# Expert choice from unscaled products, four-pair powers, tables that put 16 batches first, and a 480-element fill behind each return, in an attention and mixture-of-experts kernel

## The chip, the cores and the metric

One core of one Trainium2 chip. The metric is the device time of one execution, in microseconds (us). The median of three runs of the kernel before is 391.69 us (390.47 to 392.18).

## The reference

```python
# x: (32, 128, 128), ctx: (32, 77, 128); 16 heads of 8; 8 experts, 128 -> 512 -> 128, the best 2 of each token
x = x + attention(layernorm(x), ctx, ctx)      # softmax over the 77 context rows
z = layernorm(x)
proj = z @ Wp.T
gate_scores = l2norm(proj) @ l2norm(sim_matrix).T / temperature
top_v, top_i = top_k(gate_scores, 2)
comb = one_hot(top_i) * softmax(top_v)
out = x + sum over the two experts e of comb[e] * (gelu(z @ W1[e] + b1[e]) @ W2[e] + b2[e])
```

A row's division by its own norm doesn't change which two of its eight scores are the largest; it does change their difference, on which the softmax rests.

## The kernel before

All is in float32, with instructions and semaphores placed by hand on five engines: TensorE (PE), VectorE (DVE), ScalarE (ACT), GpSimd (POOL) and SyncE (SP), which starts most transfers.

**Attention stage.** The 32 batches of 128 tokens go in 16 pairs, J = 0 to 15, as a pipeline of steps in which the parts of several pairs are mixed in a written order. For a pair three steps back the experts are chosen: PE makes the projection and the eight products with the directions of sim_matrix (`gate`, L677); ACT sums the squares of the projection (`gated`, L1088) and copies the products (dots, L1092); POOL turns the sum into one over the norm with two small operations (`gate_power`, L506 and L509); DVE scales the products by it (`gates`, gv, L1434), finds the best two (`best`, L1441, `best_places`, L1448), their difference (L1451) and each token's place in its expert's list. POOL then writes the normalised rows to the lists in HBM, four indirect transfers (`scatter`, L457) a pair, with other work or a fill of an unused tile (`spread`, 416 elements, L527) between them.

DVE's order in a step holds, one behind the other: the maximum of the scores of a batch (L1339), gv, the subtraction of the maximum (L1349), top-8, and cxT (L1373), for which PE's projection of queries and PE's queries (L727) wait.

**Expert stage.** Each expert's list is cut into tiles of 128 rows, N_TILES = 71 at most. A table says which tile comes when. Its first part, for 41 tiles (FULL_TILES), is made from the counts of the first 24 batches (PART) in DVE's `tables(0, stage)`, at step 15 and behind it; its second, for the rest, in `tables(1, stage)` beside tiles 12 to 19. `counted` copies the counts. A tile is loaded by SP (`load_tile`, L394), turned by PE (L748), copied by DVE (xtT, L1705), multiplied up by PE (L755), given its bias by DVE (h, L1723), put through gelu by ACT (hT, L1176), multiplied down by PE (L766) and given its second bias by DVE (eo, L1699). ACT copies each tile's first weights (w1c, L1172). POOL returns the 128 rows of eo to each token's place in `results` in HBM, by an indirect transfer (`give_back`, L582), whose places (didx, L1686) DVE computes. Rings of 8 hold xt, didx and eo; DVE waits in `places` for the return 8 tiles back. Behind each return but the last few POOL fills 240 elements of an unused tile (pace, L586), and each return waits for the fill of two tiles before. The eight scatters of pairs 14 and 15 go between returns, every third tile from 7 to 28, each with a `spread` of 416 elements.

**Results.** When the first 55 tiles (PART_DONE) are back, SP loads the two results of each token, in chunks of 4 batches, chunks 0 to 5. DVE adds them to x2, weighted by p1 and p2, in `first_sum` and `second_sum` (L1616, L1621), one batch beside each of the last 11 tiles (EARLY); for chunks 3, 4 and half of 5 ACT weighs (`scaled`, L1306) and DVE adds in whole chunks (`wide_sum`, L1627). Chunk 6 is loaded when 63 tiles are back, chunk 7 when all are (`late_results`, L271). SUMMED is the order in which the chunks are summed. `steps` runs the middle tiles of each engine as a loop of 8, and the first and last ones written out.

## Time and profile before

| | |
|---|---|
| median of the runs | 391.69 us |
| the profiled execution | 392.16 us, its span 390.4 us |
| TensorE busy | 349.8 us (90%), granted clock 0.977 |
| VectorE busy | 307.2 us (79%) |
| ScalarE busy | 291.4 us (75%) |
| GpSimd busy | 251.2 us (64%) |
| DMA | 29.39 MB, 75 GB/s |

The span runs from the first to the last instruction of the profiled execution; its time has what lies around that too. PEld is TensorE's loading of weights, which overlaps PE. L numbers are lines of the kernel. In rows of the timeline, what stands in brackets is how long the engine had been idle and who released it. A row of the timeline can merge several instructions (x8).

### The profile page before, as it was taken

The page shows a single profiled execution, that of the slowest core. Times are in us where ns is not written, and L with a number is a line of the kernel's source. Part 1 is how long each engine was busy: PE and PEld are TensorE (multiplying, and loading weights), DVE is VectorE, ACT ScalarE, POOL GpSimd, SP SyncE. Part 2 cuts the span into 40 slices and gives each one's busy share as a digit, 9 for nine tenths or more (in the row PEclk, how much of TensorE's full clock was granted, in tenths as well). Part 3 has the DMA queues.
Part 4 walks back from the last instruction along what each step waited for, and adds up shares of the span by engine and source line. Part 5 has one row for each costly group of instructions (what it writes and reads, how often), then busy time and mean ns, then how long its engine had stood idle before and what let it go on. Part 6 is the DMA issues. An engine that isn't in the chain of part 4 may idle for free.

```text
span 390.4 us, 14080 instructions
## 1 busy us (share of the span) xinstructions
PE 349.8 (90%) x3585; PEld 293.2 (75%) x3586; DVE 307.2 (79%) x1042; ACT 291.4 (75%) x851; POOL 251.2 (64%) x415
## 2 busy tenths in 40 slices
PE   8899999999999999999988999778897999999950
PEld 4467777777777777777766989677797999989850
DVE  6778989999999999999899676565454566656887
ACT  4899999999999999999977564544454666655672
POOL 6532577777777777777664468566666566667560
PEclk9999999999999999999999999999989999999995
DMA  3122213331233101300002212122212122228817
GB/s 90 43 79 77 67 41 99 99 99 37 86 97 99 46 30 45 100 23 24 30 16 56 59 49 80 50 62 70 65 48 62 55 81 69 62 61 244 250 47 215
DMA packets 42601, 29.39 MB, mean 75 GB/s; under 512 B 5459, under 2 KB 39327, under 8 KB 42544
## 3 DMA queue, kind: packets, MB, share of 16 engines
q1 hardware_dynamic: 35792, 18.99, 18.3%
q0 software_dynamic: 4320, 8.53, 6.2%
q10 hardware_dynamic: 2432, 1.18, 1.0%
q8 instruction: 26, 0.43, 0.5%
q14 instruction: 31, 0.25, 0.2%
HBM read 17.53 MB, written 11.62 MB: 75 GB/s over the span
## 4 chain that ended last, share of the span: by engine, by line
PE 69%; DVE 15%; issue 8%; DVEq 2%; ACT 2%; another core or an unknown queue 1%; POOL 1%; POOLq 0%; ACTq 0%
PE ps_s L755 16%; PE ps_s L766 15%; PE ps_t L646 11%; PE ps_s L630 5%; PE ps_o L657 5%; PE ps_s L620 4%; DVE mx L1339 3%; PE ps_o L727 2%; PE ps_x L716 2%; PE ps_x L677 2%; PE ps_o L665 2%; PE ps_t L748 2%; PE ps_o L671 1%; DVE gv L1434 1%; DVE cxT L1373 1%
## 5 line engine op out<-in xcount | busy, mean ns | idle before, releaser
L582 POOL DMA_INDIRECT results<-eo,didx x71 | 69.6, 981 | 50.7 <-DVE didx L1686 26.6
L755 PE MATMUL ps_s<-xtT,w1c 128*128 128x128 f32 x568 | 78.8, 283 | 11.0 <-DVE xtT L1705 10.6
L755 PEld LDWEIGHTS ps_s<-xtT,w1c 128*128 128x128 f32 x568 | 70.6, 195 | 15.0 <-DVE xtT L1705 14.2
L457 POOL DMA_INDIRECT lists<-rows,slots x64 | 66.8, 1044 | 17.8 <-issue 15.3
L766 PE MATMUL ps_s<-w2s,hT 128*128 x568 | 77.6, 281 | 0.3 <-issue 0.3
L1074 ACT ACTIVATE pT<-ps_t 77x512 f32<-77x512 f32 x128 | 73.8, 593 | 1.7 <-PE ps_t L646 1.6
L646 PE MATMUL ps_t<-identf,pr 128*77 128x128 f32 x512 | 72.8, 275 | 0.9 <-ACT pT L1074 0.8
L1172 ACT ACTIVATE w1c<-w1s 128x512 f32 x71 | 44.7, 630 | 36.1 <-PE ps_s L755 21.0
L766 PEld LDWEIGHTS ps_s<-w2s,hT 128*128 128x128 f32 x568 | 70.7, 196 | 0.8 <-issue 0.5
L1723 DVE TENSOR_TENSOR h<-ps_s,b1T 128x512 f32<-128x512 f32 x71 | 49.0, 690 | 26.1 <-PE ps_s L755 13.1
L1176 ACT ACTIVATE hT<-h 128x512 f32<-128x512 f32 x71 | 44.7, 629 | 33.0 <-PE ps_s L766 17.1
L646 PEld LDWEIGHTS ps_t<-identf,pr 128*77 128x77 f32 x512 | 58.6, 147 | 7.5 <-issue 5.4
L1339 DVE TENSOR_REDUCE mx<-ps_s 128x8 f32<-128x616 f32 x64 | 48.1, 792 | 10.2 <-PE ps_s L630 10.2
L1699 DVE TENSOR_TENSOR eo<-ps_s,b2s 128x128 f32<-128x128 f32 x71 | 20.6, 290 | 31.4 <-PE ps_s L766 16.4
L1114 ACT ACTIVATE pr<-ps_s,mx 128x77 f32<-128x77 f32 x128 | 39.8, 329 | 1.1 <-DVE mx L1339 0.6
L1349 DVE TENSOR_TENSOR pr<-ps_s,mx 128x308 f32<-128x308 f32 (+1 forms) x64 | 39.9, 628 | 0.1
L657 PE MATMUL ps_o<-pT,vpad 77*32 77x128 f32 x1024 | 34.6, 276 | 4.0 <-ACT recT L1162 4.0
L1356 DVE TENSOR_REDUCE sums<-pr 128x12 f32<-128x924 f32 x32 | 35.3, 1102 | 0.0
L657 PEld LDWEIGHTS ps_o<-pT,vpad 77*32 77x32 f32 x1024 | 26.0, 109 | 10.6 <-ACT recT L1162 7.6
L520 POOL TENSOR_TENSOR kbd<-kT,headmask 128x616 f32<-128x616 f32 x16 | 19.4, 1214 | 17.0 <-ACT kT L1138 17.0
L1114 ACT ACTIVATION_READ_ACCUMULATOR pr<-ps_s,mx 128x1 f32 x128 | 26.9, 210 | 0.0
L630 PE MATMUL ps_s<-kbd,qT 32*128 32x308 f32 x256 | 25.6, 470 | 0.4 <-ACT qT L1156 0.4
(217 smaller groups left out, 609.7 us busy)
## 6 DMA issues: line engine op xcount, KB each, us to landing
xt<-lists SPq DMA_DIRECT2D x71, 66.0 KB
ys<-results SPq DMA_DIRECT2D x15, 256.0 KB, 3.6
xin<-in_x_dram SPq DMA_DIRECT2D x16, 128.0 KB
w1s<-in_L_ffn_W_dram SPq DMA_DIRECT2D x8, 256.0 KB
w2s<-in_L_ffn_W_dram SPq DMA_DIRECT2D x8, 256.0 KB
out_dram<-x SPq DMA_DIRECT2D x5, 256.0 KB
cin<-in_ctx_dram SPq DMA_DIRECT2D x16, 77.0 KB
results<-eo,didx POOLq DMA_INDIRECT x71
```

The costliest lines, as they stand in the source:

```text
L457: nc.gpsimd.indirect_dma_start(lists, bass.IndirectOffsetOnAxis(ap=slots[:, r, s * TOPK + k:s * TOPK + k + 1], axis=0), rows[:, r, s, k, : ...
L582: nc.gpsimd.indirect_dma_start(results, bass.IndirectOffsetOnAxis(ap=didx[:, r:r + 1], axis=0), eo[:, r, :], None, bounds_check=TOPK * NTO ...
L630: last = nc.tensor.matmul(ps_s[:, g, 0:HG * SK], qT[rws, r, s, :], kbd[rws, r, s, :, :].rearrange("p h k -> p (h k)"), start=False, stop=T ...
L646: last = nc.tensor.transpose(ps_t[0:SK, g % 2, j * P:(j + 1) * P], pr[:, s, g * HG + j, :], identf[:, :])
L657: last = nc.tensor.matmul(ps_o[g * QR:(g + 1) * QR, s * P:(s + 1) * P], vpad[0:SK, r, s * G + g, j * QR:(j + 1) * QR], pT[0:SK, g, j * P:( ...
L755: last = nc.tensor.matmul(ps_s[:, r, c * P:(c + 1) * P], w1c[:, r, c * P:(c + 1) * P], xtT[:, r, :], start=True, stop=True)
L766: last = nc.tensor.matmul(ps_s[:, 2 + r, 0:D], hT[:, r, c * P:(c + 1) * P], w2s[:, bass.ds(e + c * D, D)], start=(c == 0), stop=(c == FC - 1))
L1074: nc.scalar.activation(pT[0:SK, g, :], ps_t[0:SK, g % 2, :], ACT.Copy).then_inc(E[f"t{g}_ready"], 1)
L1114: last = nc.scalar.activation(pr[:, s, hd, :], ps_s[:, 3, (hd - HB) * SK:(hd - HB + 1) * SK], ACT.Exp, bias=mx[:, s, hd:hd + 1], accum_out ...
L1172: nc.scalar.activation(w1c[:, r, :], w1s[:, bass.ds(e, F)], ACT.Copy).then_inc(FE["w1c_ready"], 1)
L1339: nc.vector.tensor_reduce(grouped(mx[:, s, n * HG:(n + 2) * HG]), bank(n, 2), AX.X, ALU.max, negate=True).then_inc(E["maxA" if n == 0 else ...
L1723: nc.vector.tensor_tensor(h[:, r, :].rearrange("p (c t) -> p c t", c=FC), ps_s[:, r, :].rearrange("p (c t) -> p c t", c=FC), b1T[:, bass.d ...
```

## The change

1. *Choice.* `gates` goes; the best two are found in dots, unscaled. DVE multiplies the 24 (then 8) differences by one over the norm at the end (`differences`).
2. *Powers.* One over the norm is computed for four pairs at once, in steps 5, 9 and 13 and at tile 32; in the other steps POOL fills 800 elements there (`gap`). ACT waits no longer for it.
3. *Tables.* At step 11 the rows of the first 16 batches are counted too (`half_table`). The first table puts ahead the tiles that have these batches' rows, then the other full ones; it stays at 41 tiles. After HALF_DONE = 49 tiles all results of the first 16 batches are made.
4. *Results.* Chunks 0 to 3 are loaded from position 58 of SP's tile loop, when 49 tiles are back; chunks 4 and 5 from position 64, when 55 are. 17 batches are summed beside the last 17 tiles, no longer 11, and the rest in the order 4, 6, 5, 7.
5. *Fill.* The fill behind each return has 480 elements instead of 240, also behind the last ones (all but the very last). The `spread` fills stay at 416.

```diff
-    EARLY = 11
+    HALF = NB // 2
+    HALF_DONE = FULL_TILES + NE
+    POWERS = 4
+    EARLY = 17
-        SUMMED = (0, 1, 2, 3, 6, 4, 5, 7)
+        SUMMED = (0, 1, 2, 3, 4, 6, 5, 7)
...
-            late = PART_DONE + FRING + 1
+            late, later = HALF_DONE + FRING + 1, PART_DONE + FRING + 1
             steps(sp, load_tile, early, late - 1, early, late - 1, FRING)
-            all_returned(sp, PART_DONE)
-            for j in range(late, max(N_TILES, late + PART // CH)):
-                if j < N_TILES:
-                    load_tile(j, j)
-                if j < late + PART // CH:
+            all_returned(sp, HALF_DONE)
+            for j in range(late, N_TILES):
+                if j == later:
+                    all_returned(sp, PART_DONE)
+                load_tile(j, j)
+                if j - late < HALF // CH:
                     load_results(sp, j - late)
+                elif 0 <= j - later < (PART - HALF) // CH:
+                    load_results(sp, HALF // CH + j - later)
...
-            def gate_power(J, m):
-                r = m % 2
+            def gate_powers(J):
+                s = slice(2 * (J + 1 - POWERS), 2 * (J + 1))
                 after(pool, E["sq_ready"], J)
-                after(pool, E["rn_ready"], J - 1)
+                after(pool, E["rn_ready"], J // POWERS - 1)
                 settled(pool)
-                nc.gpsimd.tensor_scalar(n2c[:, :], n2[:, r, :], NORM_EPS2, 1.0, ALU.max, ALU.mult).then_inc(E["n2_ready"], 1)
-                after(pool, E["n2_ready"], J)
-                after(pool, E["gv_ready"], J - 2)
-                nc.gpsimd.tensor_tensor(rn[:, r, :], n2c[:, :], neghalf[:, :].to_broadcast([P, 2]), ALU.pow).then_inc(E["rn_ready"], 1)
+                nc.gpsimd.tensor_scalar(n2c[:, :], n2[:, s], NORM_EPS2, 1.0, ALU.max, ALU.mult).then_inc(E["n2_ready"], 1)
+                after(pool, E["n2_ready"], J // POWERS)
+                nc.gpsimd.tensor_tensor(rn[:, s], n2c[:, :], neghalf[:, :].to_broadcast([P, 2 * POWERS]), ALU.pow).then_inc(E["rn_ready"], 1)
...
+            def gap():
+                n = next(gaps)
+                if n > 1:
+                    pool.wait_ge(gapped, n - 1)
+                nc.gpsimd.memset(pace[:, 0:2, 0:400], 0.0).then_inc(gapped, 1)
...
-                if has(J, -2, NP - 1):
-                    gate_power(J - 2, m - 2)
+                if has(J, -2, NP - 1) and (J - 1) % POWERS == 0:
+                    gate_powers(J - 2)
+                if has(J, -3, NP - 1) and (J - 1) % POWERS:
+                    gap()
...
                 after_tile(pool, FE["didx_ready"], j)
+                after(pool, FE["paced"], j - 2, N_TILES - 1)
                 after_tile(pool, FE["eo_ready"], j)
-                after(pool, FE["paced"], j - 2, N_TILES - 5)
...
-                if not known(j) or j < N_TILES - 5:
-                    nc.gpsimd.memset(pace[:, m % 2, 0:240], 0.0).then_inc(FE["paced"], 1)
-                elif j == N_TILES - 2:
-                    nc.gpsimd.memset(pace[:, m % 2, 0:120], 0.0).then_inc(FE["paced"], 1)
+                if has(j, 1, N_TILES):
+                    nc.gpsimd.memset(pace[:, m % 2, 0:480], 0.0).then_inc(FE["paced"], 1)
...
-            steps(pool, give_back, 0, N_TILES - 1, LOOPED + 9, N_TILES - 6, FRING, between)
+            pool.wait_ge(gapped, next(gaps) - 1)
+            steps(pool, give_back, 0, N_TILES - 1, LOOPED + 17, N_TILES - 6, FRING, between)
...
-                if known(J - 0) and J - 0 == PART // 2 + 3:
-                    after_b(pe, E["subA"], 2 * (J - 0) - 1)
-                    count_rows(PART // 2 - 1, ps_s[:, 0, 512 - NE:512])
+                if J in (HALF // 2 + 3, PART // 2 + 3):
+                    after_b(pe, E["subA"], 2 * J - 1)
+                    count_rows(J - 4, ps_s[:, 0, 512 - NE:512])
...
-                after(act, E["rn_ready"], J - 2)
...
-                after(act, E["gv_ready"], J - 1)
+                after(act, E["idx_ready"], J - 1)
...
-            def gates(J, m):
+            def differences(part):
+                s = slice(0, PART) if part == 0 else slice(PART, NB)
+                dve.wait_ge(E["diff_ready"], PART // 2 if part == 0 else NP)
+                dve.wait_ge(E["rn_ready"], (PART if part == 0 else NB) // (2 * POWERS))
+                nc.vector.tensor_tensor(dn[:, s], diff[:, s], rn[:, s], ALU.mult).then_inc(E["dn_ready"], 1)
+
+            def best(J):
                 after(dve, E["dots_ready"], J)
-                after(dve, E["rn_ready"], J)
-                for s in range(2):
-                    last = nc.vector.tensor_scalar(gv[:, s, :], dots[:, s, :], rn[:, r, s:s + 1], MASKED, ALU.mult, ALU.max)
-                last.then_inc(E["gv_ready"], 1)
...
                 elif part == 0 and stage == 2:
-                    written(nc.vector.tensor_copy(edges[:, 0:2, :], tiles_i[:, 1, :, :]))
+                    written(nc.vector.tensor_tensor(tiles0[:, 0, :], half_tiles[:, :], tiles_i[:, 1, 0, :], ALU.min),
+                            nc.vector.tensor_copy(tiles0[:, 1, :], tiles_i[:, 1, 0, :]),
+                            nc.vector.tensor_copy(edges[:, 2, :], tiles_i[:, 1, 1, :]),
+                            nc.vector.tensor_tensor(todo[:, 0:NE], half_tiles[:, :], tiles_i[:, 1, 0, :], ALU.min))
                 elif part == 0 and stage == 3:
-                    written(nc.vector.tensor_tensor_scan(cum[:, 0:W], ones16[:, 0:W], now, 0.0, ALU.mult, ALU.add))
+                    written(nc.vector.tensor_tensor(todo[:, NE:W], tiles0[:, 1, :], tiles0[:, 0, :], ALU.subtract))
+                elif part == 0 and stage == 4:
+                    written(nc.vector.tensor_tensor_scan(cum[:, 0:W], ones16[:, 0:W], todo[:, 0:W], 0.0, ALU.mult, ALU.add))
...
+            def half_table(stage):
+                if stage == 0:
+                    dve.wait_ge(cnt_copied, 1)
+                    written(nc.vector.tensor_scalar(tiles_i[:, 0, 0, :], cnt[:, 0, :], float(P - 1), None, ALU.add))
+                    return
+                dve.wait_ge(tab_step, tab_steps[0])
+                if stage == 1:
+                    written(nc.vector.tensor_scalar(tiles_i[:, 1, 0, :], tiles_i[:, 0, 0, :], P.bit_length() - 1, None,
+                                                    ALU.arith_shift_right))
+                else:
+                    written(nc.vector.tensor_copy(half_tiles[:, :], tiles_i[:, 1, 0, :]))
...
             second_sum(EARLY - 1)
-            first_sum(EARLY)
-            second_sum(EARLY)
-            dve.wait_ge(weighted, 1)
-            wide_sum(3, 0)
-            dve.wait_ge(weighted, 2)
-            wide_sum(3, 1)
+            for b in range(EARLY, 5 * CH):
+                first_sum(b)
+                second_sum(b)
```

## Rows read from the trace of the kernel before

**Rows 1.** Windows: us, busy (instructions) of PE, PEld, DVE, ACT, POOL; clock, DMA.

```profile
65.00:90.00 25.00, 24.22 (x296) 18.72 (x294) 24.05 (x81) 23.75 (x84) 19.12 (x31) 1.00 0.28 86
280.00:305.00 25.00, 20.44 (x147) 19.70 (x146) 11.59 (x37) 11.86 (x19) 14.75 (x23) 0.86 0.19 55
305.00:320.00 15.00, 15.00 (x137) 15.00 (x137) 9.75 (x33) 9.87 (x17) 9.59 (x16) 1.00 0.24 66
```

**Rows 2.** Windows, VectorE's output of a tile (L1699) alone: us, busy (tiles), clock, DMA.

```profile
221.60:303.20 81.60, 9.30 (x32) 0.96 0.21 60
304.30:336.70 32.40, 4.95 (x17) 1.00 0.24 68
368.20:374.80 6.60, 1.14 (x4) 1.00 0.36 105
```

**Rows 3.** Waits: who waited for whom, us in all, times, longest.

```profile
PEld ps_s L755 <- DVE xtT L1705: 14.2, 15, 2.7
...
PEld ps_o L727 <- DVE cxT L1373: 4.4, 13, 0.7
```

**Rows 4.** Timeline, expert stage: start, us, engine, line, what (idle before and releaser).

```profile
227.94 0.98 POOL L582 DMA_INDIRECT results<-eo,didx  x1 [0.17 <-POOL pace L586]
...
233.51 1.06 PE L766 MATMUL ps_s<-w2s,hT 128*128 x8
...
234.53 0.98 POOL L582 DMA_INDIRECT results<-eo,didx  x1 [0.17 <-issue]
...
236.11 0.29 DVE L1699 TENSOR_TENSOR eo<-ps_s,b2s 128x128 f32<-128x128 f32 x1 [1.50 <-PE ps_s L766]
...
359.65 0.97 POOL L582 DMA_INDIRECT results<-eo,didx  x1 [0.17 <-issue]
```

**Rows 5.** Timeline, first and last of four close issues, and VectorE behind them.

```profile
240.47 0.97 POOL L582 DMA_INDIRECT results<-eo,didx  x1 [0.16 <-issue]
...
244.84 0.97 POOL L457 DMA_INDIRECT lists<-rows,slots  x1 [0.17 <-issue]
...
246.49 0.69 DVE L1723 TENSOR_TENSOR h<-ps_s,b1T 128x512 f32<-128x512 f32 x1 [3.73 <-remote]
```

**Rows 6.** Timeline, a return in the stretch that runs well, and VectorE behind it.

```profile
333.29 0.97 POOL L582 DMA_INDIRECT results<-eo,didx  x1 [0.40 <-POOL pace L586]
...
334.23 0.29 DVE L1699 TENSOR_TENSOR eo<-ps_s,b2s 128x128 f32<-128x128 f32 x1 [0.31 <-issue]
```

**Rows 7.** Lines L527 and L586, GpSimd's fills: ns least/median/most, first and last start.

```profile
L527 POOL MEMSET pace<- x13: 458/463/477, 191.4 to 294.3; 128x416 f32 x13
...
L586 POOL MEMSET pace<- x66: 312/319/368, 225.9 to 372.0; 128x240 f32 x66
```

**Rows 8.** Chain of waits in an attention step, and the timeline's row ahead of L727.

```profile
78.71 0.35 DVE gv L1434 x2
...
80.37 0.70 PE ps_o L727 x2
...
79.27 1.04 PE L646 MATMUL ps_t<-identf,pr 128*77 128x128 f32 x8
```

**Rows 9.** Timeline, a small operation of the first table.

```profile
199.15 0.15 DVE L1525 TENSOR_SCALAR tiles_i<-tiles_i 128x16 int32<-128x16 int32 x1
```

**Rows 10.** Timeline of the end, and the loads of results (KB each, us to landing).

```profile
372.04 0.34 DVE L1616 SCALAR_TENSOR_TENSOR x<-ys,p,x 128x128 f32<-128x128 f32 x1
...
378.68 1.31 POOL L582 DMA_INDIRECT results<-eo,didx  x1 [0.17 <-issue]
...
381.27 0.36 SPq L271 DMA_DIRECT2D ys<-results  x1
...
385.93 1.13 DVE L1616 SCALAR_TENSOR_TENSOR x<-ys,p,x 128x128 f32<-128x128 f32 x4
...
ys<-results SPq DMA_DIRECT2D x15, 256.0 KB, 3.6
...
ys<-results ACTq DMA_DIRECT2D x1, 256.0 KB, 4.0
```

More of the change, by code:

```diff
@@ L211, in xattn_moe_kernel @@
         warm = sb("warm", [P, 2])
-        pace = sb("pace", [P, 6, 416])
+        pace = sb("pace", [P, 6, 480])
         ps_s = est.enter_context(nc.psum_tensor("ps_s", [P, 4, 512], f32))
@@ L412, in _ @@
             late_results(sp, 0)
-            for c in (EARLY // CH, 3, 6):
+            for c in (4, 6):
                 store(sp, c)
@@ L522, in keys_by_head @@
                                         ).then_inc(E["kbd_ready"], 1)
+            gaps = itertools.count(1)
+            def gap():
[3 more added lines that the diff above has]
+                nc.gpsimd.memset(pace[:, 0:2, 0:400], 0.0).then_inc(gapped, 1)
             def spread(n):
@@ L526, in spread @@
                     pool.wait_ge(spaced, n - 3)
-                nc.gpsimd.memset(pace[:, 2 + n % 4, :], 0.0).then_inc(spaced, 1)
+                nc.gpsimd.memset(pace[:, 2 + n % 4, 0:416], 0.0).then_inc(spaced, 1)
             def step(J, m):
@@ L1447, in best_places @@
                 for s in range(2):
-                    last = nc.vector.max_index(idx8[:, s, :], top8[:, s, :], gv[:, s, :])
+                    last = nc.vector.max_index(idx8[:, s, :], top8[:, s, :], dots[:, s, :])
                 last.then_inc(E["idx_ready"], 1)
@@ L1505, in tables @@
                     if part == 0:
-                        dve.wait_ge(cnt_copied, 1)
+                        dve.wait_ge(cnt_copied, 2)
                     else:
-                        dve.wait_ge(cnt_done, 3)
-                        dve.wait_ge(cnt_copied, 2)
+                        dve.wait_ge(cnt_done, 4)
+                        dve.wait_ge(cnt_copied, 3)
                 else:
                     dve.wait_ge(tab_step, tab_steps[0])
-                W = NE if part == 0 else PARTS * NE
+                W = PARTS[part] * NE
                 def twice(ap):
                     return ap.rearrange("p a e -> p (a e)")[:, 0:W]
-                now = edges[:, 0, :] if part == 0 else edges[:, 1:1 + PARTS, :].rearrange("p a e -> p (a e)")
+                now = (tiles0[:, :, :] if part == 0 else edges[:, 1:1 + PARTS[1], :]).rearrange("p a e -> p (a e)")
                 if part == 0 and stage == 0:
-                    written(nc.vector.tensor_copy(tiles_i[:, 0, 0, :], cnt0[:, :]),
-                            nc.vector.tensor_scalar(tiles_i[:, 0, 1, :], cnt0[:, :], float(P - 1), None, ALU.add),
-                            nc.vector.scalar_tensor_tensor(starts[:, 1, 0, :], cnt0[:, :], -float(P), list_base[:, 0, :],
-                                                           ALU.add, ALU.add))
+                    written(nc.vector.tensor_copy(tiles_i[:, 0, 0, :], cnt[:, 1, :]),
+                            nc.vector.tensor_scalar(tiles_i[:, 0, 1, :], cnt[:, 1, :], float(P - 1), None, ALU.add),
+                            nc.vector.scalar_tensor_tensor(starts[:, 1, 0:2, :], cnt[:, 1, :].unsqueeze(1).to_broadcast([P, 2, NE]),
+                                                           -float(P), list_base[:, 0:2, :], ALU.add, ALU.add))
                 elif part == 0 and stage == 1:
@@ L1554, in tables @@
                     if part == 0:
-                        written(nc.vector.tensor_scalar(upto[:, 0:NE], ahead[:, 0:NE], float(FULL_TILES), 0.0, ALU.add, ALU.max))
+                        written(nc.vector.scalar_tensor_tensor(upto[:, :], ahead[:, NE:W], float(FULL_TILES), tiles0[:, 0, :], ALU.add, ALU.max))
                 elif stage == HEADS[part] + 2:
@@ L1563, in tables @@
                                                     oh_t[:, 0:W].unsqueeze(1).to_broadcast([P, 3, W]), ALU.mult))
+                    if part == 0:
+                        written(nc.vector.tensor_tensor(edges[:, 1, :], half_tiles[:, :], edges[:, 0, :], ALU.max))
                 elif stage == HEADS[part] + 4:
@@ L1681, in beside @@
                     table_rows(1)
+                elif j == 53:
+                    differences(1)
             def places(j, m):
@@ L1744, in step @@
                     tables(0, 10)
-                if has(J, -3, NP - 1):
-                    gates(J - 3, m - 3)
                 if known(J) and J == PART // 2 + 3 + 1:
@@ L1782, in step @@
                     maximum(J, 0, 0)
-                if known(J - 0) and J - 0 == PART // 2 + 3:
-                    counted()
+                if J in (HALF // 2 + 3, PART // 2 + 3):
+                    counted(0 if J == HALF // 2 + 3 else 1)
                 if has(J, 0):
@@ L1905, in _ @@
             dve.wait_ge(p_step, 6)
-            for c in SUMMED[4:]:
+            for c in SUMMED[5:]:
                 after_y(dve, c)
-                if c == 4:
-                    dve.wait_ge(weighted, 3)
+                if c == 5:
+                    dve.wait_ge(weighted, 1)
                     wide_sum(c, 0)
-                    dve.wait_ge(weighted, 4)
-                    wide_sum(c, 1)
-                elif c == 5:
-                    for b in range(c * CH, (c + 1) * CH):
-                        first_sum(b)
-                    dve.wait_ge(weighted, 5)
+                    dve.wait_ge(weighted, 2)
                     wide_sum(c, 1)
```

125 lines of the change are left out of this document (63 added, 62 removed).

## The prediction

> **What bounds it now.** I read the windows first. In the attention stage three engines are nearly full at once: TensorE 24.2 of 25 us, VectorE 24.1, ScalarE 23.8 [rows 1]. TensorE is the bound there, and has only 0.8 us idle in 25 us, which hold some two pair steps. The expert stage is different. Where it runs well, TensorE is busy for all of 15 us [rows 1], and 17 tiles take 32.4 us, 1.91 each; but the first 32 tiles take 81.6 us, 2.55 each [rows 2]. So some 20 us are lost among the first 32 tiles, and the question is to what.
>
> The list of waits says how TensorE loses it: 14.2 us in 15 waits for VectorE's copy of the turned tokens, L1705 [rows 3]. But VectorE is idle half of that stage [rows 1], so it is late because it was itself held. The timeline shows by what. TensorE's down product, 1.06 us long, starts at 233.51 and so ends at 234.57; VectorE, idle, takes its result only at 236.11, with TensorE named as the releaser, while TensorE goes on with the next tile [rows 4]. Between lies a return of results by GpSimd that starts at 234.53, 1.46 us behind the one before. Four issues in a row (240.47, 241.92, 243.38, 244.84, rows 5 have the first and the last) do it on a larger scale: VectorE sits idle 3.73 us until 246.49, 0.7 us after the last of them ends [rows 5]. I counted 24 indirect issues that start within 1.50 us of the one before and aren't the kernel's last two; the first is at 227.94, the last at 359.65 [rows 4]. Nearly all have such a hold of 1.3 to 1.5 us behind their start. In contrast the return at 333.29 starts 1.69 us behind its neighbour, and VectorE waits 0.31 us there, like anywhere else [rows 6]. In the well running stretch no spacing is under 1.60. It feeds itself: a hold makes VectorE late, then two or three outputs come quickly, GpSimd returns them at its closest spacing, and that makes the next hold.
>
> **The change, part by part.** *The fill behind a return.* 240 elements take 319 ns and 416 take 463 [rows 7], 0.82 ns an element, so 480 take 516. The closest spacing goes from 1.46 to 0.97 + 0.52 + 0.17 = 1.66 us. No back-to-back issue at that spacing is in the trace. Its neighbours are 1.59 to 1.61, where some are held and some not (a scatter's filler has 416 elements, and the issue behind it such a spacing), and 1.69, not held [rows 6]. From below the gain is nothing; from above it is all 14.2 us of waits [rows 3], plus the slow clock: between 280 and 305 the granted clock was 0.86 on average, so part of the time was at 1.2 GHz instead of 2.4 [rows 1], among waits of up to 2.7 us [rows 3]: 0.14 x 25 = 3.5 us. I take nearly the upper end, since 1.66 is nearest to 1.69, and give back 2.0 us for the scatters of the last two pairs: their own filler stays at 416 elements, so eight spacings stay at about 1.6 and perhaps half are held. **-15.7 us.**
>
> GpSimd's own load grows: tiles 7 to 28 carry eight scatters, so 22 returns and 8 scatters take 22 x 1.66 + 8 x 1.60 = 49.3 us, while TensorE needs 22 x 1.91 = 42.0. It falls 7.3 us behind. Cover: the ring of 8 outputs, 15.3 us at this pace, less the usual 1.1 us from output to return and about 2.6 for the landing (378.68 to 381.27 at the end, rows 10) leaves 11.6. So it costs nothing, and is made good at 0.25 us a tile afterwards. If that cover went, VectorE would wait in L1686. By the Trainium skill's page "GPSIMD Engine Reference" (section 3.1, 1.03 cycles an element, with 1.2 GHz from section 1) the 240 more elements would take 0.206 us against 0.197 from the rows, and the lag would be 7.5 us: the same sum.
>
> *Gates.* In the chain of waits gv (L1434, 0.35 us for its two instructions) stands ahead of VectorE's subtraction, its top-8 and cxT, and TensorE's queries (L727) wait for the last of these [rows 8]. Without gv cxT could come 0.35 us earlier; but TensorE's transposes ahead of L727 run from 79.27 for 1.04 us, to 80.31, and L727 starts at 80.37 [rows 8]: it would soon be its own bound. Bounds: nothing, and 4.4 us, TensorE's whole wait there [rows 3]. I take 0.17 us, half the mean wait, for 13 steps: **-2.2 us**. GpSimd's two small operations become, in three steps of four, one fill of 800 elements, 0.78 us by the rate above, hidden: GpSimd is busy 19.1 of 25 us [rows 1]. Waits removed are off the path; dots now waits for idx_ready of the pair before, a step old.
>
> *Tables.* Step 11 gets a count, its copy and three small operations. A small one takes some 0.15 us [rows 9], so +0.6. The table of the first 41 tiles gets five more operations and one more dependent stage, in the chain that lets tile 0 begin, where VectorE is full: +0.8, between 0.3 and 1.6. Wider operands (16 or 32 for 8 or 24) cost nothing visible. Together **+1.4 us**. The order of the first 41 tiles changes, not their number.
>
> *Results.* Chunks 0 to 3 are loaded 6 tiles earlier and summed from tile 54 instead of 60, beside tiles that leave VectorE idle (where VectorE alone sets the pace, a summed tile takes 6.6 / 4 = 1.65 us against TensorE's 1.91 [rows 2]). It waits for tile 48's return, some 5 us late by the lag, and a load of 3.6 to 4.0 us [rows 10]: about 9 us, against 10.5 until tile 54. Behind the last output VectorE has about 2.3 us less to do before chunk 7. But the last return starts two spacings of 1.66 behind the third last, at 379.3 by the old clock instead of 378.68, and chunk 7 then lands near 385.9, where its sums begin now at 385.93 [rows 10]. Old: VectorE and the landing tie; new: the landing alone. **-0.1 us**, between -2 and +0.6.
>
> Sum: -15.7 - 2.2 + 1.4 - 0.1 = -16.6 us. The profiled execution took 392.16 (span 390.4 and 1.76 around it), so 375.6; the median is 0.47 below that execution: **375.1 us**.
>
> **The rivals.** *Holds stay in part.* In a chain of 20 returns without a gap 1.66 may add up to too little, as 1.59 did in places. Half of the 17.7 us stays: 391.7 - 8.9 - 0.9 = 382. For it: GpSimd will have such chains from tile 7 on. Against: spacing is above every held one.
>
> *The holds stay whole, each longer (slower).* If what holds the signals is GpSimd issuing without a pause, and not the spacing, each of the 24 close issues is held still, and its chain is 0.20 us longer: +4.7, against -0.9 elsewhere: 395.5. It decides if a spacing of 1.66 is held like 1.46; the quiet stretch with 1.6 to 1.9 speaks against.
>
> *GpSimd becomes the bound.* If a wait early on or a loop's edge (3.5 us between the returns before and after 336) brings the lag over 11.6 us, VectorE waits at didx for each tile until 28: the lag's excess, 3 to 5 us: 379.
>
> *The longer fill shuts VectorE out.* Each sum shares its time with a fill; if the fill held it up by its whole 0.52 us, a summed tile would take 2.17, 0.26 over TensorE, and 17 of them 4.4 us more: 379.5. But the sum at 372.04, which shares its time with a fill that starts with it, takes 0.34 us [rows 10], no more than others. The Trainium skill's "SBUF — State Buffer" (section "Who interferes with whom") has the lock, and exempts a GpSimd instruction that only writes; by it this rival is nothing.
>
> *It does nothing to the stage.* Tile loads or the results' own transfers turn out to be late next: 391.
>
> **How the numbers follow.** Forecast 0.58 (its own range 369 to 380), holds in part 0.20, GpSimd bound 0.07, fill shuts out 0.03, nothing 0.05, slower 0.07. Faster is 0.58 + 0.20 + 0.07 + 0.03 = 0.88. What a measurement of this kernel can tell from no change is 0.5%, 2 us. The low end takes all waits, the clock and the tail: -17.7 - 4.4 + 0.9 - 2 = -23.2, 368; the high end goes past the partial case to 386, where 5.7 us of gain are left, and leaves out "nothing" and "slower", 0.12.
>
> **What would show it.** Right: returns never closer than 1.6 us; the 15 waits of L755 for L1705 down to a few; the first 32 tiles at 2.1 us or less each; granted clock 1.00 throughout; cxT earlier in a step; the step at about 12.3 us; GpSimd behind but nobody waiting at L1686; chunk 7 landing last. Wrong: idle gaps of VectorE of 1.3 us or more behind close returns; VectorE's didx waiting for a return; a first sum that waits for chunk 0.

## The result, and the profile after

The changed kernel takes 386.59 us (median of 10 runs, 384.25 to 387.20) against 391.93 of the kernel before (10 runs beside it): ratio 0.985, 95% interval 0.982 to 0.988. It is faster by 5.3 us. The forecast was 375.1, and 386.59 lies just outside its range (368 to 386). The profiled execution took 387.73 us (span 385.9). Where one execution of a kernel ran slower than its others at a lower granted clock (one of e2 and one of e9), the ratios below leave it out.

VectorE's output of a tile splits the span into three. The rows give its first and last start, for the kernel before and for the changed one:

```profile
L1699 DVE TENSOR_TENSOR eo<-ps_s,b2s x71: 274/291/292, 221.6 to 377.3; 128x128 f32<-128x128 f32 x71
```

```profile
L1728 DVE TENSOR_TENSOR eo<-ps_s,b2s x71: 274/291/293, 230.3 to 372.8; 128x128 f32<-128x128 f32 x71
```

From the first to the last output the stage fell from 155.7 to 142.5 us: -13.2, where I forecast -15.7. Behind the last output the kernel takes 13.1 us, before and after. But the first output comes 8.6 us **later** (by the two timelines 230.25 for 221.63), where I forecast 0.8 sooner. That is what ate the gain.

**The expert stage.** Windows of the changed kernel (us; busy time and instructions of PE, PEld, DVE, ACT, POOL; clock; DMA), to be read beside [rows 1]; then its waits, beside [rows 3], and its fills, beside [rows 7]:

```profile
65.00:90.00 25.00, 23.84 (x288) 18.40 (x292) 24.17 (x78) 23.13 (x82) 18.36 (x28) 1.00 0.26 80
265.00:290.00 25.00, 23.30 (x199) 22.23 (x197) 15.53 (x58) 14.12 (x23) 22.53 (x31) 1.00 0.26 72
305.00:320.00 15.00, 14.33 (x128) 14.09 (x128) 9.16 (x29) 9.35 (x16) 12.28 (x18) 1.00 0.25 71
```

```profile
DVE h L1752 <- PE ps_s L773: 10.6, 23, 1.0
POOL results L600 <- DVE didx L1715: 9.6, 12, 2.3
PEld ps_s L773 <- DVE xtT L1734: 2.2, 4, 0.9
```

```profile
L604 POOL MEMSET pace<- x70: 512/519/573, 234.5 to 374.2; 128x480 f32 x70
L538 POOL MEMSET pace<- x10: 778/783/790, 51.6 to 208.5; 128x800 f32 x10
```

The weight load waited 14.2 us in 15 waits for the turned tokens; now it waits 2.2 in 4. The granted clock is 1.00 in all three windows, where it was 0.86 in the slow part of the stage. The fills take what the sum said, 0.52 and 0.78 us. The longest time from a tile's output to its return is 3.6 us, where 1.2 is usual: GpSimd falls 2.4 us behind and not the 7.3 of the forecast, and VectorE never waits for a return.

The holds of TensorE's signals have not gone, though. Timeline of the changed kernel (start, us, engine, line, what; in brackets the idle time before and its releaser):

```profile
250.03 0.97 POOL L600 DMA_INDIRECT results<-eo,didx  x1 [0.16 <-issue]
...
251.69 0.97 POOL L600 DMA_INDIRECT results<-eo,didx  x1 [0.17 <-issue]
...
252.43 1.09 PE L784 MATMUL ps_s<-w2s,hT 128*128 x8
...
253.34 0.97 POOL L466 DMA_INDIRECT lists<-rows,slots  x1 [0.17 <-issue]
253.37 0.69 DVE L1752 TENSOR_TENSOR h<-ps_s,b1T 128x512 f32<-128x512 f32 x1 [0.92 <-PE ps_s L773]
```

These issues stand 1.65 us apart. TensorE goes on to its next product at 252.43, so the up product is done at about that time; VectorE still idles 0.92 us, until 253.37, behind the issue at 251.69. The longest such wait for the up product is 1.0 now and was 2.5 us. By a rough count in the two timelines VectorE idles 0.5 us or more for a finished product behind 14 of the 26 closest issues before (1.35 to 1.50 us apart) and behind 18 of 56 now (1.59 to 1.69 us apart). So the spacing of 1.65 leaves holds, fewer and shorter; that they no longer grow into one another is my reading and not shown.

**The attention stage.** One step, from the reciprocals L1373 to the next. Rows of the changed kernel:

```profile
101.68 0.35 DVE L1373 RECIPROCAL rec<-sums 128x32 f32<-128x32 f32 x1
101.71 1.01 POOL L466 DMA_INDIRECT lists<-rows,slots  x1 [0.16 <-issue]
101.95 0.18 DVE L1426 BATCH_NORM_AGGREGATE mv<-st 128x2 f32<-128x6 f32 x2
102.07 1.58 DVE L1378 COPY recx<-rec 128x256 f32<-128x256 f32 x1
102.72 0.78 POOL L538 MEMSET pace<- 128x800 f32 x1
...
103.80 0.41 PE L751 MATMUL ps_o<-identf,recx 128*128 128x128 f32 x2 [0.73 <-DVE recx L1378]
...
104.25 0.38 ACT L1179 ACTIVATE recT<-ps_o 128x256 f32<-128x256 f32 x1 [0.97 <-PE ps_o L751]
...
115.50 0.35 DVE L1373 RECIPROCAL rec<-sums 128x32 f32<-128x32 f32 x1
```

and the same place in the kernel before:

```profile
100.70 0.35 DVE L1361 RECIPROCAL rec<-sums 128x32 f32<-128x32 f32 x1
100.72 1.01 POOL L457 DMA_INDIRECT lists<-rows,slots  x1 [0.16 <-issue]
...
101.09 0.29 DVE L1366 COPY recx<-rec 128x256 f32<-128x256 f32 x1
...
113.14 0.35 DVE L1361 RECIPROCAL rec<-sums 128x32 f32<-128x32 f32 x1
```

VectorE's copy `recx` starts 0.37 us behind the scatter's start in both. Before, it takes 0.29 us. Now it takes 1.58 and ends at 103.65, 0.15 us after GpSimd's gap fill of 800 elements (102.72 + 0.78 = 103.50). TensorE idles 0.73 us for it and ScalarE 0.97. The step is 13.82 us long instead of 12.44. Four copies of the sixteen are like this (1.56 to 1.59 us), and exactly the steps behind them last 13.79 to 14.01 us. In each the fill is recorded 0.63 to 0.65 us behind the copy's start; a copy that starts 1.02 us ahead of a fill (at 89.54) takes 0.33, and one that starts 0.30 us behind a fill's start (at 156.31) ends 0.16 us after the fill. Steps with `gate_powers` in place of the fill last 12.35 to 12.36. Three more long steps stand where the tables are made: 14.25 (the half table, from 141.67), 14.45 and 14.25 (the last two).

My theory from here (L): GpSimd's gap fill keeps VectorE's copy from finishing until it is over. Main rival (O): the steps are longer by the new order of the work. For the stage, theory S: the spacing alone brought the 13 us; rival (W): the new order of the waits did.

### The profile page after: what moved, and what is told of

Its sections match the earlier page's. It is cut to its first block, busy times and chain, and to the rows that moved or that the text cites. A ratio compares the mean times of both kernels' runs of the same rounds, so it can differ in the third digit from the quotient of the medians.

```text
span 385.9 us, 13959 instructions
## 1 busy us (share of the span) xinstructions
PE 345.9 (90%) x3586; PEld 288.9 (75%) x3587; DVE 317.4 (82%) x1030; ACT 288.4 (75%) x839; POOL 265.9 (69%) x405
## 4 chain that ended last, share of the span: by engine, by line
PE 60%; DVE 21%; issue 9%; ACT 3%; DVEq 2%; DMA 2%; POOL 2%; another core or an unknown queue 0%; POOLq 0%; ACTq 0%
PE ps_s L773 15%; PE ps_s L784 13%; PE ps_t L664 9%; PE ps_o L675 7%; PE ps_s L648 3%; DVE sums L1368 3%; DVE mx L1351 3%; PE ps_s L638 3%; DVE rows L1436 2%; PE ps_t L766 2%; DVE pr L1361 1%; DVE recx L1378 1%; PE ps_o L751 1%; ACT recT L1179 1%; PE ps_x L695 1%
## 5 line engine op out<-in xcount | busy, mean ns | idle before, releaser
L773 PE MATMUL ps_s<-xtT,w1c 128*128 128x128 f32 x568 | 76.4, 277 | 2.4 <-DVE xtT L1734 1.2
L466 POOL DMA_INDIRECT lists<-rows,slots x64 | 65.2, 1019 | 17.4 <-issue 15.2
L664 PE MATMUL ps_t<-identf,pr 128*77 128x128 f32 x512 | 73.6, 276 | 3.3 <-ACT pT L1092 1.7
L784 PE MATMUL ps_s<-w2s,hT 128*128 x568 | 76.1, 277 | 0.0
L773 PEld LDWEIGHTS ps_s<-xtT,w1c 128*128 128x128 f32 x568 | 69.0, 192 | 4.5 <-DVE xtT L1734 2.2
L784 PEld LDWEIGHTS ps_s<-w2s,hT 128*128 128x128 f32 x568 | 69.0, 192 | 0.4 <-issue 0.2
L604 POOL MEMSET pace<- 128x480 f32 x70 | 36.6, 523 | 0.0
L505 POOL TENSOR_SCALAR ve<-mv 128x2 f32<-128x2 f32 x16 | 3.1, 192 | 43.8 <-DVE mv L1409 37.4
L528 POOL TENSOR_TENSOR kbd<-kT,headmask 128x616 f32<-128x616 f32 x16 | 19.5, 1217 | 16.6 <-ACT kT L1155 16.5
```

The source lines that it names most:

```text
L466: nc.gpsimd.indirect_dma_start(lists, bass.IndirectOffsetOnAxis(ap=slots[:, r, s * TOPK + k:s * TOPK + k + 1], axis=0), rows[:, r, s, k, : ...
L664: last = nc.tensor.transpose(ps_t[0:SK, g % 2, j * P:(j + 1) * P], pr[:, s, g * HG + j, :], identf[:, :])
L773: last = nc.tensor.matmul(ps_s[:, r, c * P:(c + 1) * P], w1c[:, r, c * P:(c + 1) * P], xtT[:, r, :], start=True, stop=True)
L784: last = nc.tensor.matmul(ps_s[:, 2 + r, 0:D], hT[:, r, c * P:(c + 1) * P], w2s[:, bass.ds(e + c * D, D)], start=(c == 0), stop=(c == FC - 1))
```

## The experiments

All times are given as a ratio to the kernel before on the same chip where chips differ; it took 392.0 us beside the first eight experiments, 395.5 beside e9 and the two e10, 392.8 beside the last.

**e1: small instructions for the gap fill.**

```diff
-                nc.gpsimd.memset(pace[:, 0:2, 0:400], 0.0).then_inc(gapped, 1)
+                nc.gpsimd.tensor_scalar(pace[:, 0, 0:2], neghalf..., NORM_EPS2, 1.0, ALU.max, ALU.mult).then_inc(gapped, 1)
+                pool.wait_ge(gapped, 2 * n - 1)
+                nc.gpsimd.tensor_tensor(pace[:, 1, 0:2], pace[:, 0, 0:2], neghalf..., ALU.pow).then_inc(gapped, 1)
```

> The changed kernel with each gap fill of 800 elements replaced by the pair of small GpSimd instructions that stood there before (a tensor_scalar and a pow of 128x2, on scratch data). Theory L (the fill keeps VectorE's copy L1378 from finishing until it is over, 1.58 us instead of 0.29): the copy is back at 0.29 in every step, the steps of 13.8 to 14.3 us fall to 12.35 as those without a fill are now, and the first expert output comes 8 to 9 us sooner than at 230.25; time 376 to 379. Rival O (the steps are longer for another cause: the gate work moved, unscaled products, the new order of the scatters): steps stay at 13.8 to 14.3, time 385 to 388. Rival H (GpSimd's returns hold up TensorE's signals after the pow, as in the kernel before): steps between 12.4 and 13, time 379 to 382.

Operands are shortened in the excerpt. 379.63 us (379.02 to 380.67), ratio 0.968 [0.963, 0.972], 7.0 us under the changed kernel. The same place in this kernel:

```profile
100.60 0.35 DVE L1377 RECIPROCAL rec<-sums 128x32 f32<-128x32 f32 x1
100.62 1.01 POOL L466 DMA_INDIRECT lists<-rows,slots  x1 [0.16 <-issue]
100.87 0.18 DVE L1430 BATCH_NORM_AGGREGATE mv<-st 128x2 f32<-128x6 f32 x2
100.99 0.29 DVE L1382 COPY recx<-rec 128x256 f32<-128x256 f32 x1
...
101.71 0.24 POOL L538 TENSOR_SCALAR pace<-neghalf 128x2 f32<-128x2 f32 x1
...
113.07 0.35 DVE L1377 RECIPROCAL rec<-sums 128x32 f32<-128x32 f32 x1
```

Same scatter, same moment, and the copy is done in 0.29 us; the step takes 12.47. First output at 224.6, last at 365.9. Of theory L the copy holds: in no step does it take more than 0.46 us but one (0.71, beside a scatter). The sizes do not: the first output comes 5.6 us sooner and not 8 to 9, the steps of 13.8 to 14.0 fall to 12.2 to 13.0, not all to 12.35, and the time is 0.6 above its range. The three steps at the tables stay long (14.56, 13.83, 14.68). Rival O is out. Rival H, a hold behind the pow, foresaw 379 to 382 and steps of 12.4 to 13, and isn't excluded as a small part of it.

**e3: the gap fill stays, the copy gets two inputs.**

```diff
-                nc.vector.tensor_copy(recx..., rec[:, :]...)
+                nc.vector.tensor_tensor(recx..., rec[:, :]..., rec[:, :]..., ALU.max)
```

> The changed kernel with its gap fills, but the copy L1378 written as a tensor_tensor of two inputs (the maximum of rec and rec: same values). Theory L in its narrow form (only the form with one input is kept waiting by the fill): the instruction takes 0.4 to 0.5 us in all steps, the steps fall to 12.5 to 12.6, time 378 to 381. Wide form (any VectorE instruction on SBUF alone that meets the fill is kept waiting, as sel L1471 with its two inputs seems to be, 357 ns on average against 180 before): it still takes up to 1.6 us and the time stays at 385 to 388. Rival O: the instruction is short and the steps stay long, 385 to 388.

380.71 us (380.51 to 381.62), ratio 0.971 [0.967, 0.976]; first output at 223.8.

```profile
99.73 0.35 DVE L1373 RECIPROCAL rec<-sums 128x32 f32<-128x32 f32 x1
99.75 1.01 POOL L466 DMA_INDIRECT lists<-rows,slots  x1 [0.16 <-issue]
...
100.12 0.43 DVE L1378 TENSOR_TENSOR recx<-rec 128x256 f32<-128x256 f32 x1
...
100.77 0.78 POOL L538 MEMSET pace<- 128x800 f32 x1
...
101.05 0.20 PEld L751 LDWEIGHTS ps_o<-identf,recx 128*128 128x128 f32 x2 [0.42 <-issue]
```

The fill is as long as before and at the same place, and now nobody waits for it: the instruction takes 0.43 us. So the meeting of this copy with this fill is worth 230.25 - 223.8 = 6.4 of the 8.6 us. The Trainium skill's "SBUF — State Buffer" (section "Who interferes with whom") says that a copy in its two-port mode contends with GpSimd for a shared pair of ports, which whichever of the two issues first holds for its whole instruction, while an instruction with two SBUF inputs contends only with a GpSimd instruction that reads SBUF. On which form waits for the fill, the traces of the changed kernel (1.58 us) and of e3 (0.43) agree. On who comes first they do not by the recorded starts: the copy's is 0.65 us ahead of the fill's, and still the copy waits. Nor does every meeting with GpSimd cost: in e1 the copy runs within the scatter (100.62 to 101.63) and takes 0.29.

**e2: no gap at all.**

```diff
-                nc.gpsimd.memset(pace[:, 0:2, 0:400], 0.0).then_inc(gapped, 1)
```

> The changed kernel without any gap fill and with nothing in its place, so that two scatters of a step stand directly behind each other. Theory L: the copy L1378 is at 0.29 us throughout. What the gap was put there against then shows: scatters about 1.1 us apart, TensorE's signals up to 1.4 us late once in a step. If that falls where nobody waits, the steps are 12.3 to 12.5 and the time 376 to 379; if it falls on the chain, 13.0 to 13.7 and 380 to 387. Rival O: steps stay at 13.8 to 14.3 with or without the fill, and the time stays at 385 to 388.

388.39 us (386.10 to 389.01) without the profiled execution, which took 394.25; ratio 0.989 [0.983, 0.995]. The copy is at 0.29 to 0.34 us where a gap fill stood, as L said, but the time is 1.4 us over what I had allowed for a hold on the chain. In the profiled execution steps are up to 15.0 us long (17.5 at the tables). A hold in it:

```profile
89.81 1.01 POOL L466 DMA_INDIRECT lists<-rows,slots  x1 [0.16 <-issue]
...
90.84 0.44 PE L748 MATMUL ps_o<-identf,recx 128*128 128x128 f32 x2
91.13 0.96 POOL L466 DMA_INDIRECT lists<-rows,slots  x1 [0.30 <-issue]
92.57 0.39 ACT L1176 ACTIVATE recT<-ps_o 128x256 f32<-128x256 f32 x1 [1.45 <-PE ps_o L748]
```

TensorE's product ends at 91.28 and ScalarE learns of it at 92.57: a hold, behind a scatter 1.32 us after its neighbour. Something must stand between the scatters: this kernel is 8.8 us slower than the one with the small pair. How many such holds make up the 8.8 us was not counted, as the one profile is of an execution that took longer than the others.

**e4: 240 elements behind each return again.**

```diff
-                    nc.gpsimd.memset(pace[:, m % 2, 0:480], 0.0).then_inc(FE["paced"], 1)
+                    nc.gpsimd.memset(pace[:, m % 2, 0:240], 0.0).then_inc(FE["paced"], 1)
```

> The changed kernel with the fill behind each return at 240 elements again instead of 480, nothing else. Theory S (the spacing of the returns is what took 13.2 us out of the expert stage, since TensorE's signals are no longer late): the stage from the first to the last expert output goes back from 142.5 to 154 to 156 us, waits of the weight load L773 for xtT come back by the dozen us, and the time is 398 to 400. Rival W (the other order of GpSimd's two waits ahead of a return, or the fewer small instructions in the stage, brought it): the stage stays under 145 and the time under 389.

404.21 us (400.38 to 405.34), ratio 1.028 [1.021, 1.034], 4 us over the range of S. The weight load L773 waits 14.0 us in 14 waits for xtT again. The stage takes 161.2 us (229.8 to 391.0), 18.7 more than with 480 elements: in the changed kernel the longer fill is worth more than the 13.2 us between the two kernels. It is 5.5 us longer than in the kernel before with the same fill; which other part of the change costs these was not taken apart.

**e5: the kernel before with this one part.**

```diff
-                after(pool, FE["paced"], j - 2, N_TILES - 5)
+                after(pool, FE["paced"], j - 2, N_TILES - 1)
...
-                if not known(j) or j < N_TILES - 5:
-                    nc.gpsimd.memset(pace[:, m % 2, 0:240], 0.0).then_inc(FE["paced"], 1)
...
+                if has(j, 1, N_TILES):
+                    nc.gpsimd.memset(pace[:, m % 2, 0:480], 0.0).then_inc(FE["paced"], 1)
```

> The kernel before with one part of the change: the fill behind each return at 480 elements up to the last but one, GpSimd's two waits ahead of a return in their old order. Theory S (spacing of the returns alone): from the first to the last expert output 142 to 144 us instead of 155.7, the part ahead of it as before (first output at 221 to 222), time 377.5 to 380.5. Rival W (the new order of the waits, or the absence of the gates, has a share in it): the stage takes 146 us or more and the time is over 382.

378.87 us (377.73 to 379.77), ratio 0.968 [0.963, 0.974].

```profile
L1697 DVE TENSOR_TENSOR eo<-ps_s,b2s x71: 275/292/294, 221.0 to 362.7; 128x128 f32<-128x128 f32 x71
```

141.7 us for the stage, the rest as before. The weight load's waits for xtT are 2.4 us in 6. Theory S holds against W, as the waits ahead of a return are in their old order here, and this one part alone is better than the whole change by 7.7 us.

**e6 and e9: what the gate pair is worth.** e6 is e3 with two `tensor_scalar` of 128x8 back ahead of the maxima. e9 is e5 with the unscaled choice alone: no gate pair, the small power instructions once a step, tables as before.

```diff
+                for s in range(2):
+                    nc.vector.tensor_scalar(gv[:, s, :], dots[:, s, :], neghalf[:, :], MASKED, ALU.mult, ALU.max)
```

```diff
-                if has(J, -3, NP - 1):
-                    gates(J - 3, m - 3)
...
-                    last = nc.vector.max(top8[:, s, :], gv[:, s, :])
+                    last = nc.vector.max(top8[:, s, :], dots[:, s, :])
```

> The changed kernel with the two-input form of the copy, and with the pair of small VectorE instructions of the gates back at the place of the maxima (their result goes to scratch). My forecast priced taking the pair away at 2.2 us in all. If that was right, the steps of 12.35 us are 12.5 and more and the time is 382 to 384. Rival N (VectorE was not the bound where the pair stood): the steps stay at 12.35 to 12.4 and the time stays within 1 us of the kernel without the pair, 379 to 381.5.

> The kernel before with the fill of 480 elements behind the returns and one more part of the change: best experts from the unscaled products, without VectorE's gate pair, the small power instructions kept once a step where they were, no gap fill, the tables as before. My forecast priced the gate pair at 2.2 us: by it the steps of 12.44 us fall to 12.2 to 12.3, the first expert output comes at 218.5 to 219.5 and the time is 376 to 377.5, against 378.87 with the pair. Rival N (another engine sets the step, so that VectorE's saved time becomes idle time): steps stay at 12.3 to 12.45, first output at 220.3 to 221.3, time 378 to 379.5. Against the changed kernel with small instructions in place of the gap fills (379.63) it also shows what the half tables and the power of four pairs at once are worth: the forecast had them at a cost of 1.4 us, the traces so far suggest 2 to 3.

e6: 384.30 us, ratio 0.982 [0.978, 0.987], first output at 226.8, 3.0 us later than in e3. Put back, the pair costs what I had forecast, and more. But e9, which takes it out of the kernel before, gains nothing: ratio 0.974 [0.971, 0.978] against 0.968 [0.963, 0.974] of e5, first output at 223.4 against 221.0, steps still 12.3 to 12.8 and 13.2 and 14.1 at the end. On the same chip as e9 two kernels with the pair have their first output at 221.5 and 221.6. The intervals of the two ratios touch, so a loss in the whole time isn't shown; that there is no gain of 2.2 us is. Rival N had foreseen that there is none, but a first output at 220.3 to 221.3 and not at 223.4. e9 also changes what ScalarE waits for (idx_ready of the pair before) and adds `differences`; why the steps at its end get longer I can't tell.

**e7, e10: other lengths of the fill.** e7 is e3 with 640 elements; the e10 are e5 with 400 and 560.

```diff
-                    nc.gpsimd.memset(pace[:, m % 2, 0:480], 0.0).then_inc(FE["paced"], 1)
+                    nc.gpsimd.memset(pace[:, m % 2, 0:640], 0.0).then_inc(FE["paced"], 1)
```

> The changed kernel with the two-input form of the copy, and the fill behind each return at 640 elements instead of 480 (by the rows of the 416 and 480 fills about 0.67 us instead of 0.52). If the returns are still so close at 480 that TensorE's signals come late, the expert stage falls from 142.3 us to 138 to 141 and the time to 376 to 379. If GpSimd is the bound of the stage by now (scatter 0.98, fill 0.67, 0.12 between them: 1.8 us against 2.0 us of a tile), it stays within 1 us of 142.3 or grows, time 380 to 384.

> The kernel before with 400 elements in the fill behind each return. With 240 the stage of the expert outputs takes 155.7 us and with 480 141.7. If TensorE's signals are late only when two returns are closer than some spacing, the gain comes at once past it: at 400 (0.44 us, returns at least 1.56 us apart) either nearly all of it is there, time 378 to 381, or half or less, 385 to 391. I expect the latter, as the close returns of the kernel before had spacings up to 1.57.

> The kernel before with 560 elements in the fill behind each return (about 0.6 us, returns at least 1.72 us apart). 640 elements were 1.6 us worse than 480 in the stage on the changed kernel. If what the longer spacing still brings in prompt signals is more than what GpSimd's longer work costs, 376.5 to 378.5; if the best is already passed, 379 to 382.

e7: 383.64 us, ratio 0.980 [0.974, 0.986]. e10 with 400: 388.27, ratio 0.984 [0.981, 0.988], 151.5 us for the stage (221.6 to 373.1). With 560: 377.50, ratio 0.954 [0.951, 0.958], 140.4 us (221.5 to 361.9), **the fastest of all kernels here**. From 240 over 400, 480 to 560 elements back-to-back returns are some 1.46, 1.59, 1.65 and 1.72 us apart, and TensorE's weight load waits 14.2, 10.9, 2.4 and 0.8 us for the turned tokens: these waits fall most between 400 and 480. The times don't show such a step: beside the kernel before on the same chip they are 1.6, 3.2 and 4.6% shorter. The stages of 155.7 and 141.7 us (240, 480) can't be set beside 151.5 and 140.4 (400, 560), as the chip of the latter runs the kernel before 3.5 us slower; on it, from 400 to 560, the stage falls by 11.1 us. Why 640 loses, its timeline shows:

```profile
333.45 0.97 POOL L600 DMA_INDIRECT results<-eo,didx  x1 [0.17 <-issue]
...
335.23 0.97 POOL L600 DMA_INDIRECT results<-eo,didx  x1 [0.17 <-issue]
336.54 0.35 DVE L1645 SCALAR_TENSOR_TENSOR x<-ys,p,x 128x128 f32<-128x128 f32 x1 [6.92 <-DMA ys<-results]
...
337.53 0.63 ACT L1193 ACTIVATE hT<-h 128x512 f32<-128x512 f32 x1 [6.95 <-PE ps_s L784]
```

VectorE stands 6.92 us at the first sum, because the results it sums are returned too late: GpSimd runs at 1.78 us a return and is behind, and this kernel sums six tiles earlier than the one before. Between 288 and 320 TensorE had been busy all the time. Whether 640 would lose in the kernel before, which sums later, was not run.

**e8 and e11: the tables, and who is kept waiting.** The cast L1628 of the half table, 8 elements, takes 0.95 us in e3. e8 is e3 with this cast and two of the first table written with two inputs. e11 is e8 with two scratch instructions of 8 float32 elements ahead of L1628's:

```diff
-                    written(nc.vector.tensor_copy(half_tiles[:, :], tiles_i[:, 1, 0, :]))
+                    nc.vector.tensor_tensor(probe[:, 0:NE], fill[:, 0:NE], list_base[:, 0, :], ALU.max)
+                    nc.vector.tensor_copy(probe[:, NE:2 * NE], list_base[:, 1, :])
+                    written(nc.vector.tensor_tensor(half_tiles[:, :], fill[:, 0:NE], tiles_i[:, 1, 0, :], ALU.max))
```

> The changed kernel with the two-input form of the copy, and the three casts from whole numbers in the tables (L1628 of the half table, 0.95 us for 8 elements; two in the first table, 1.02 and 0.96 us) written as a maximum with a column of zeros, of two inputs. Theory L, narrow form (one input, kept waiting by GpSimd's instruction; two inputs, not): all three fall to 0.15 to 0.2 us, the step of the half table falls from 14.25 to 13.3 to 13.6 us, and the time is 1 to 2 us under that of the copy alone, 378 to 380. Wide form (an instruction behind a kept-waiting one, or with data of other types, waits too): they still take 0.7 to 1.0 us, the step stays at 14.25, time 380 to 381.

> The kernel of the table casts with two more instructions of 8 elements straight ahead of the one at L1628, where GpSimd's 1.2 us instruction for the keys runs: first a maximum of two float32 inputs, then a copy of float32, both to scratch. In the run before, the first VectorE instruction at this place took 0.94 us and ended with GpSimd's. If any instruction with all its operands in SBUF is kept waiting, the maximum takes 0.8 to 0.9 us and the two behind it 0.15. If float32 with two inputs is free, the maximum takes 0.15 and the copy of float32 0.7 to 0.9. If only what has whole numbers (or bf16) in it waits, both are short and the third takes 0.7 or more.

e8: 380.46 us, ratio 0.972 [0.967, 0.976]; nothing gained, the half table's step stays at 14.25. Two of its three instructions did become short, though. These stand at the gap fill of the first table, in e3 and then in e8:

```profile
201.70 1.02 DVE L1539 CAST tiles<-tiles_i 128x8 f32<-128x8 int32 x1
...
201.91 0.78 POOL L538 MEMSET pace<- 128x800 f32 x1
```

```profile
202.10 0.15 DVE L1539 TENSOR_TENSOR tiles<-fill,tiles_i 128x8 f32<-128x8 f32 x1
...
202.31 0.78 POOL L538 MEMSET pace<- 128x800 f32 x1
```

The other cast falls from 0.96 to 0.15 us likewise, and the step is no shorter for it: what bounds it was not found. L1628's stays at 0.94 us with two inputs. e11:

```profile
149.09 1.21 POOL L529 TENSOR_TENSOR kbd<-kT,headmask 128x616 f32<-128x616 f32 x1 [0.49 <-ACT kT L1156]
149.38 0.95 DVE L1629 TENSOR_TENSOR probe<-fill,list_base 128x8 f32<-128x8 f32 x1
150.25 0.16 DVE L1630 COPY probe<-list_base 128x8 f32<-128x8 f32 x1
150.33 0.15 DVE L1631 TENSOR_TENSOR half_tiles<-fill,tiles_i 128x8 f32<-128x8 f32 x1
```

The first instruction waits for GpSimd's `kbd` (149.09 + 1.21 = 150.30; 149.38 + 0.95 = 150.33) although it has two float32 inputs; those behind it are short. At this place a cast (e3) and two-input instructions (e8, e11) all wait. So my narrow form, two inputs are free, fell. A two-input instruction was free of the fill (e3, e8), which only writes, and is not free of `kbd`, which reads. By the rule of the Trainium skill's page told under e3, the trace agrees.

## Why the prediction was wrong, step by step

*The fill behind a return, -15.7.* Between the two kernels the stage fell by 13.2; the fill alone brought 14.0 in the kernel before (e5) and 18.7 in the changed one (e4), of which other parts of the change took 5.5 back. The size was nearly right, the reason half: I took a spacing of 1.66 us to be free of holds, and a third of the issues near that spacing still have one. The one return at 1.69 [rows 6] was too little to rest on, and "nearly all" of the close issues was too much: by the rough count it was about half. What is measured is that TensorE's weight loads no longer wait (2.2 us for 14.2). The rival in which the holds stay whole and only get longer is out. What the scatters' own filler at 416 costs was not tested; behind the ten issues at its spacing, 1.59 and 1.60 us, seven have a hold. That GpSimd falls behind without cost held at 480, with 2.4 us where I had 7.3, since a tile took 2.1 us and not 1.91; at 640 the price came where I had said a wrong forecast would show, at a first sum that waits for its results.

*GpSimd's two small operations become one fill, "hidden: GpSimd is busy 19.1 of 25 us", 0.* **This is the step that failed.** It asked whether GpSimd had time, and not whom a long GpSimd instruction shuts out. It cost 6.4 us up to the first output by e3 (5.6 by e1), and 5.9 (e3) to 7.0 us (e1) in the medians. I had this mechanism among the rivals, at 0.03, but only at the fill behind the returns and for the sums, which have two inputs; the sums take 0.34 us in the changed kernel, as before. The same page of the Trainium skill tells copies from instructions with two inputs, and I had written down its exemption without the form that it holds for, and never asked for the copy. The profile of before had the sign: copies at the start of the kernel that meet `kbd` took up to 0.45 us instead of 0.29, and the `tensor_scalar` of the rows, which meets scatters, up to 0.81 instead of 0.40:

```profile
L1366 DVE COPY recx<-rec x16: 284/293/453, 25.5 to 214.6; 128x256 f32<-128x256 f32 x16
```

```profile
L1424 DVE TENSOR_SCALAR rows<-x,mv,rstd x32: 400/405/814, 35.2 to 227.1; 128x256 f32<-128x256 f32 x32
```

One place even had a fill in it:

```profile
212.10 1.35 DVE L1424 TENSOR_SCALAR rows<-x,mv,rstd 128x256 f32<-128x256 f32 x2
...
212.83 0.46 POOL L527 MEMSET pace<- 128x416 f32 x1
```

The first of the two ends 0.08 us after the scatter (0.81 us), the second, which takes 0.61 us, ends at 213.45, 0.16 us after the fill. A range between the least and the most of one form, with equal operands, is what to look for.

*Gates, -2.2.* Measured: no gain (e9). I saw that TensorE's transposes end 0.06 us ahead of L727 in the step, so that there was little room, and priced half of it all the same. The lower bound would have been right. That the pair costs 3 us when it is put back into the changed kernel (e6) says that the step has less room for VectorE there; that was not taken apart further.

*Tables, +1.4.* In e3, where the copy no longer waits, the half table's step is 14.25 us, against 12.29 of the step at that place before, and the last two steps take 28.4 against 26.4. From these +3.9 come off 1.0 us that lie between the last reciprocals and the first output (7.4 us before, 6.4 after) and 0.7 in the step behind the half table (12.83 to 12.10): +2.2, which is all of e3's first output over that of before (223.8 for 221.6), as the other steps cancel out (one of them is 1.0 us longer). I had counted 0.15 us for each small operation; the one that meets `kbd` takes 0.95, and two that meet a gap fill 1.02 and 0.96. It is the same omission, but e8, which frees the latter two, gains nothing. That it is the tables alone that lengthen the last two steps was not tested.

*Results and tail, -0.1.* Measured 0.0. VectorE waits 2.0 us for the last results, as forecast.

Together: +8.6 - 13.2 + 0.1 = -4.5 us of span, and the measured medians differ by 5.3. Of the some 12 us between the span's -4.5 and the forecast of -16.6 the copy and the fill make 6.4, gates and tables 3.0 (+2.2 measured, -0.8 forecast), the stage 2.5.

## What to carry to other kernels

A filler that is only there to take time still takes something: ask of each long instruction on one engine which instructions of its neighbour it keeps waiting, not only whether its own engine has room. A spread between least and most of one form in the profile can show such a meeting before a change makes it longer. And test parts alone: the fill behind the returns alone gave 18 us with 560 elements (0.954), the whole change 5.

## What the runs showed of the hardware

A copy that starts 0.36 us behind a scatter's start is done in 0.29 us if small instructions follow the scatter (e1), and takes 1.58 if a fill follows it directly, though the fill is recorded only 0.65 us later. What GpSimd does in between, the trace doesn't show.

VectorE can get TensorE's finished products 0.9 us late behind indirect issues even 1.65 us apart. The hold does less harm the wider the spacing is: from 1.46 over 1.59 and 1.65 to 1.72 us TensorE's weight load waited 14.2, 10.9, 2.4 and 0.8 us for the turned tokens. Why an indirect issue holds a signal, and why the waits fall so much for 0.06 us between 1.59 and 1.65, stays open.
